# Transposing softmax weights by DMA instead of on TensorE, in a decoder layer on one core

## What was changed

ScalarE and VectorE split the weights of a unit to a high and a low fp16 part while they are still untransposed in SBUF, in one buffer `prob_s` (high and low, 1280 columns each, not doubled). SyncE then issues two DMA transposes for each unit, each of 128 x 1280 fp16 elements (320 KB) from `prob_s` into the doubled `prob_t`: the high part when ScalarE is done with it, the low part when VectorE is. The split of a unit waits for both transposes of the unit before it. The transposes on TensorE and the splits from PSUM are gone. The blocks are laid out so that blocks of one k tile lie four apart, the output products take them with that step, in five sets of three matmuls instead of four, and the loads of SyncE are put in a new order between the transposes.

```diff
+S_AT = {3: 0, 2: 4 * P, 0: 7 * P, 1: 8 * P}
+S_BANKS = ((3,), (2, 0), (1,))
-        prob_t = sb("prob_t", [P, 2, 2, S_COLS], F16)
+        prob_s = sb("prob_s", [P, 2, S_COLS], F16)
+        prob_t = sb("prob_t", [P, 2, 2, S_BLOCKS, P], F16)
...
+            def turn(g, n):
+                sp.wait_ge(p_hi, UNITS * g + n + 1)
+                sp.sem_inc(sp_passed)
+                if not (isinstance(g, int) and g == 0 and n < 2):
+                    sp.wait_ge(pv_done, UNITS * g + n - 1)
+                    sp.sem_inc(sp_passed)
+                sp.dma_start_transpose(prob_t[:, n % 2, 0, :, :], prob_s[:, 0, :]).then_inc(p_turned[n % 2], 16)
+                sp.wait_ge(p_lo, UNITS * g + n + 1)
+                sp.sem_inc(sp_passed)
+                sp.dma_start_transpose(prob_t[:, n % 2, 1, :, :], prob_s[:, 1, :]).then_inc(p_turned[n % 2], 16)
...
             def group(g, last):
-                load_wq((g, 2))
-                load_wo((g, 0))
-                load_side(g, False, 0, ctx_in[2 * g])
-                load_wq((g, 3))
-                load_wo((g, 1))
+                turn(g, 0)
+                if last:
+                    load_a(0)
+                else:
+                    load_wq((g, 4))
+                    load_up(g)
+                turn(g, 1)
+                load_wo((g, 2))
+                turn(g, 2)
                 store_ctx(g, False, 0)
                 load_side(g, False, 1, ctx_in[2 * g + 1])
...
+                turn(g, 3)
+                load_wo((g, 3))
+                turn(g, 4)
...
-                def pt_split(n, i):
...
+                def p_split(n):                       # ScalarE
+                    act.wait_ge(prob_normed, UNITS * g + n + 1)
+                    if not (first and n == 0):
+                        if n >= 1:
+                            act.wait_ge(p_turned[(n - 1) % 2], 32 * (UNITS // 2 * g + (n - 1) // 2 + 1))
+                        else:
+                            act.wait_ge(p_turned[1], 32 * (UNITS // 2 * g))
+                    split_hi(prob_s[:, 0, :], prob[:, n % 2, :], p_hi, 1.0)
...
                 for u in range(STEPS):
+                    if 1 <= u <= UNITS:
+                        p_split(u - 1)
                     if u < UNITS and not short:
                         exponentials(u)
...
+                def p_split(n):                       # VectorE, after the scores of unit u = n + 1 are read
+                    dve.wait_ge(p_hi, UNITS * g + n + 1)
+                    split_lo(prob_s[:, 1, :], prob[:, n % 2, :], prob_s[:, 0, :], p_lo, 1.0)
...
-                def turn(n, i):                       # TensorE
-                    if not (first and n == 0 and i < 2):
-                        pe.wait_ge(pt_lo, 3 * (UNITS * g + n) + (0, -1, 1)[i])
-                    at = 0
-                    for k in PT_TURNS[i]:
-                        for q in range(k, QT):
-                            ins = nc.tensor.transpose(
-                                ps[:, PT_BANK[i], at:at + P],
-                                prob[:, n % 2, S_AT[q] + k * P:S_AT[q] + (k + 1) * P], ident[:, :])
-                            at += P
-                    ins.then_inc(pt_done, 1)
...
                 def outputs(n):
-                    pe.wait_ge(pt_lo, 3 * (UNITS * g + n) + 2)
+                    pe.wait_ge(p_turned[n % 2], 32 * (UNITS // 2 * g + n // 2 + 1))
...
+                    split_product(ps[:, PV_BANK, O_AT[0]:O_AT[0] + P],
+                                  [(lambda i: v_sb[:, i, n % 2, 0, :], lambda j: prob_t[:, n % 2, j, S_AT[0] // P, :])])
+                    for k in range(QT):
+                        tiles = QT - max(k, 1)
+                        ins = split_product(ps[:, PV_BANK, 0:tiles * P],
                                             [(lambda i: v_sb[:, i, n % 2, k, :],
+                                              lambda j: prob_t[:, n % 2, j, k:k + 4 * tiles - 3:4, :])],
+                                            start=k == 0, stop=k == QT - 1)
```

More of the change, by code:

```diff
@@ L45 @@
 MASKED = -1.0e30
[L48 to L54, removed]
+S_AT = {3: 0, 2: 4 * P, 0: 7 * P, 1: 8 * P}
+S_BANKS = ((3,), (2, 0), (1,))
+S_BLOCKS = 10
+S_COLS = S_BLOCKS * P
+O_AT = {q: (QT - 1 - q) * P for q in range(QT)}
 PV_BANK = 5
@@ L202, in decoder_layer @@
         ctx_q = h_t[:, :, :, :].bitcast(BF16)
-        x_q = prob_t[:, :, 0, 0:DIM].bitcast(BF16)
+        x_q = prob_t[:, :, 0, 0:KT, :].rearrange("p a k n -> p a (k n)").bitcast(BF16)
         x_qt = q_t[:, 0:2, :, :].rearrange("p a b c -> p a (b c)").bitcast(BF16)
@@ L241, in decoder_layer @@
         inv_done = sem("inv_done")
-        pt_lo = sem("pt_lo")
+        p_lo = sem("p_lo")
         o_lo = sem("o_lo")
@@ L251, in decoder_layer @@
         exp_done = sem("exp_done")
-        pt_hi = sem("pt_hi")
+        p_hi = sem("p_hi")
         o_hi = sem("o_hi")
@@ L295, in decoder_layer @@
         scores_done = sem("scores_done")
-        pt_done = sem("pt_done")
+        p_turned = [sem(f"p_turned{n}") for n in range(2)]
         pv_done = sem("pv_done")
@@ L400, in load_up, with first_group @@
                 sp.dma_start(up_in[:, :, :, :], wup[g + 1]).then_inc(up_loaded, 16)
-            def group(g, last):
-                load_wq((g, 2))
-                load_wo((g, 0))
-                load_side(g, False, 0, ctx_in[2 * g])
-                load_wq((g, 3))
-                load_wo((g, 1))
+            def first_group():
+                turn(0, 0)
+                load_wq((0, 4))
+                load_up(0)
+                turn(0, 1)
+                load_side(0, True, 1, b_w[:, 1, :])
+                load_wo((0, 2))
+                turn(0, 2)
+                load_side(0, True, 2, b_w[:, 2, :])
+                load_wq((0, 5))
+                turn(0, 3)
+                load_side(0, True, 3, b_w[:, 3, :])
+                load_wo((0, 3))
+                turn(0, 4)
+                load_side(0, True, BT, ctx_in[0])
+                load_wq((0, 6))
+                turn(0, 5)
+                load_wo((0, 4))
+                turn(0, 6)
+                store_ctx(0, True, 0)
+                load_side(0, True, BT + 1, ctx_in[1])
+                load_wq((0, 7))
+                turn(0, 7)
+                load_wo((0, 5))
+                store_ctx(0, True, 1)
+                load_side(1, False, 0, ctx_in[2])
+            def group(g, last):
+                turn(g, 0)
[7 more added lines that the diff above has]
+                turn(g, 2)
                 store_ctx(g, False, 0)
@@ L410, in group @@
                 if last:
-                    load_a(0)
-                    load_wo((g, 2))
                     load_a(1)
-                    load_wo((g, 3))
+                else:
+                    load_wq((g, 5))
+                turn(g, 3)
+                load_wo((g, 3))
+                turn(g, 4)
+                if last:
                     load_a(2)
+                else:
+                    load_wq((g, 6))
+                turn(g, 5)
+                if last:
                     load_a(3)
                     load_ctx(0)
-                    store_ctx(g, False, 1)
+                else:
+                    load_wo((g, 4))
+                turn(g, 6)
+                store_ctx(g, False, 1)
+                if not last:
+                    load_side(g + 1, False, 0, ctx_in[2 * g + 2])
+                    load_wq((g, 7))
+                turn(g, 7)
+                if last:
                     load_ctx(1)
                 else:
[L421 to L426, removed]
+                    load_wo((g, 5))
+            for n in range(2):
+                sp.dma_start(wo_in[:, n, :], wo[n]).then_inc(wo_loaded[n], 16)
+            load_side(0, True, 0, b_w[:, 0, :])
+            for n in range(2, 4):
+                load_wq((0, n))
             first_group()
@@ L604, in o_split @@
                     split_hi(o_t[:, n // 2, 0, b * SEQ:(b + 1) * SEQ], ps[:, PV_BANK, :], o_hi, O_OUT)
-                def pt_split(n, i):
[L607 to L613, removed]
+                def p_split(n):
[3 more added lines that the diff above has]
+                            act.wait_ge(p_turned[(n - 1) % 2], 32 * (UNITS // 2 * g + (n - 1) // 2 + 1))
+                        else:
+                            act.wait_ge(p_turned[1], 32 * (UNITS // 2 * g))
+                    split_hi(prob_s[:, 0, :], prob[:, n % 2, :], p_hi, 1.0)
                 def exponentials(n):
@@ L638, in group @@
                         split_hi(up[:, 0, :, :, :], up_in[:, :, :, :], up_hi, S_W)
-                    if 1 <= u <= UNITS:
-                        pt_split(u - 1, 0)
-                        pt_split(u - 1, 1)
                     if u < UNITS:
@@ L659, in group @@
                         k_hi(1, gen_number(g, last, ("k", 1)), GEN_BANK[uses[("k", 1)] % 2])
-                    if 1 <= u <= UNITS:
-                        pt_split(u - 1, 2)
                     if u == STEPS - 1:
@@ L884, in group @@
```

(28 more changed lines are left out.)

## The computation

```python
def attn(h, Wq, Wk_down, Wv_down, Wk_up, Wv_up, Wo):
    q = (h @ Wq.T).reshape(b, s, H, D).transpose(0, 2, 1, 3)
    ...                                   # k, v from two low-rank products
    k = jnp.repeat(k, H // HK, axis=1)
    v = jnp.repeat(v, H // HK, axis=1)
    scores = jnp.einsum('bhqd,bhkd->bhqk', q, k) / sqrt(D)
    scores = jnp.where(causal, scores, -1e9)
    attn = jax.nn.softmax(scores, axis=-1)
    out = jnp.einsum('bhqk,bhkd->bhqd', attn, v)
    return out.transpose(0, 2, 1, 3).reshape(b, s, H * D) @ Wo.T
x = x + attn(layernorm(x), ...)
x = x + fake_quant(layernorm(x)) @ fake_quant(ctx)
x = x + gated_low_rank_ffn(layernorm(x))
```

## Baseline

| | before |
|---|---|
| median of 3 runs | 1232.4 us (1232.38 to 1232.5) |
| span of the profiled execution | 1233.0 us |
| TensorE (PE) busy | 1195.8 us, 97% |
| VectorE (DVE) busy | 797.5 us, 65% |
| ScalarE (ACT) busy | 476.1 us, 39% |
| GpSimd (POOL) busy | 224.6 us, 18% |
| DMA queue of SyncE | 21440 packets, 67.19 MB, 15.4% of 16 engines |

### Profiler output for the unedited kernel

One profiled execution on the slowest core, in us unless ns is written; L12 is line 12 of the kernel. 1 busy time (PEld: TensorE's weight loads), 2 busy tenths in 40 slices (PEclk: granted clock), 3 DMA queues, 4 the chain that ended last, 5 costly groups with the idle time before them and its releaser, 6 DMA issues.

```text
span 1233.0 us, 20119 instructions
## 1 busy us (share of the span) xinstructions
PE 1195.8 (97%) x7088; PEld 664.7 (54%) x7088; DVE 797.5 (65%) x1782; ACT 476.1 (39%) x1082; POOL 224.6 (18%) x310
## 2 busy tenths in 40 slices
PE   5999999999999999999999999999999999979997
PEld 4865555555555555555555555555555554445553
DVE  8747665666566656765666566656665667789873
ACT  4446630663066306620563056305630563122211
POOL 3003310330034002410231023102320231000000
PEclk9999999999999999999999999999999999989999
DMA  6102202112011201120012002200220034000001
GB/s 250 68 3 69 94 30 92 66 38 94 1 53 49 94 0 43 59 94 0 33 69 94 0 20 82 94 0 12 90 94 0 8 114 153 1 1 18 35 35 52
DMA packets 21484, 67.78 MB, mean 55 GB/s; under 512 B 2368, under 2 KB 2496, under 8 KB 21440
## 3 DMA queue, kind: packets, MB, share of 16 engines
q1 hardware_dynamic: 21440, 67.19, 15.4%
HBM read 58.80 MB, written 8.39 MB: 54 GB/s over the span
## 4 chain that ended last, share of the span: by engine, by line
PE 84%; DVE 10%; ACT 3%; issue 1%; DMA 0%; POOL 0%; DVEq 0%; ACTq 0%
PE ps L1100 74%; PE ps L1213 5%; PE ps L1339 3%; ACT prob L620 1%; DVE prob L894 1%; DVE stats L737 1%; DVE q_t L729 1%; DVE prob_t L729 1%; ACT q_t L498 1%; PE ps L1355 1%; DVE prob L753 1%; PE ps L1406 1%; DVE wq_sb L729 1%; DVE o_t L729 0%; DVE wo_sb L729 0%
## 5 line engine op out<-in xcount | busy, mean ns | idle before, releaser
L1100 PE MATMUL ps<-h_t,wq_sb 128*128 128x512 f16 x1536 | 350.6, 379 | 0.0
L1100 PE MATMUL ps<-wo_sb,o_t 128*128 128x512 f16 x1536 | 342.4, 379 | 7.3 <-DVE x_sb L866 2.3
L475 POOL TENSOR_SCALAR prob<-prob,row_inv 128x128 f32<-128x128 f32 (+3 forms) x256 | 184.3, 738 | 761.8 <-DVE row_inv L854 761.8
L620 ACT ACTIVATE prob<-prob,neg_max 128x128 f32<-128x128 f32 (+3 forms) x256 | 140.5, 549 | 314.8 <-DVE neg_max L900 314.8
L866 DVE SCALAR_TENSOR_TENSOR x_sb<-ps,x_sb 128x512 f32<-128x512 f32 x256 | 176.0, 691 | 132.7 <-PE ps L1100 132.7
L1100 PEld LDWEIGHTS ps<-wo_sb,o_t 128*128 128x128 f16 x1536 | 147.7, 98 | 191.3 <-DVE q_t L729 9.4
L1100 PEld LDWEIGHTS ps<-h_t,wq_sb 128*128 128x128 f16 x1536 | 150.3, 98 | 155.6
L729 DVE SCALAR_TENSOR_TENSOR o_t<-ps,o_t 128x512 f16<-128x512 f32 x64 | 44.2, 691 | 149.4 <-ACT o_t L498 149.4
L498 ACT ACTIVATE prob_t<-ps 128x512 f16<-128x512 f32 (+1 forms) x192 | 92.6, 517 | 120.6 <-PE ps L1213 120.6
L1100 PE MATMUL ps<-prob_t,v_sb 128*128 128x512 f16 (+3 forms) x768 | 114.8, 299 | 0.0
L1100 PE MATMUL ps<-k_t,q_t 128*128 128x384 f16 (+3 forms) x768 | 114.8, 299 | 0.0
(11 more groups left out here) (113 smaller groups left out, 968.1 us busy)
## 6 DMA issues: line engine op xcount, KB each, us to landing
wq_in<-in_wq SPq DMA_DIRECT2D x32, 512.0 KB, 6.1
wo_in<-in_wo SPq DMA_DIRECT2D x32, 512.0 KB, 4.3
side_in<-in_ctx SPq DMA_DIRECT2D x16, 512.0 KB, 4.2
x_sb<-in_x SPq DMA_DIRECT2D x8, 512.0 KB, 8.7
ctx_quantised<-side_out SPq DMA_DIRECT2D x16, 256.0 KB, 2.1
h_t<-ctx_quantised SPq DMA_DIRECT2D x2, 2048.0 KB, 8.9
out<-x_sb SPq DMA_DIRECT2D x8, 512.0 KB, 2.6
o_t<-in_wdown SPq DMA_DIRECT2D x4, 512.0 KB, 7.9
```

The costliest lines, as they stand in the source:

```text
L475: ins = nc.gpsimd.tensor_scalar(at, at, row_inv[:, u % 2, q:q + 1], S_P, ALU.mult, ALU.mult)
L620: ins = nc.scalar.activation(at, at, ACT.Exp, bias=neg_max[:, n % 2, q:q + 1], scale=SOFTMAX, accum_out=row_sum[:, n % 2, q:q + 1])
L1100: ins = nc.tensor.matmul(out_, lhs(i), rhs(j), start=start and n == 0, stop=stop and n == 3 * len(pairs) - 1)
```

## A guess before measuring

TensorE was taken to bound the attention groups. Removing its transposes saves 70 us, less a few at the first unit and the groups' ends, with other changes nearly free: 1172 us, range 1158 to 1290.

## Measured

The kernel now needs 4.1% less time.

The changed kernel takes 1182.2 us (median; 1179.5 to 1183.3) against 1232.5 us before, timed side by side: ratio 0.959, 95% interval 0.957 to 0.960. It is faster by 50.3 us; the profiled execution spans 1181.3 us.

What follows compares the result with a forecast made beforehand.

Steps and rivals of the forecast that it cites:

- The removed term: Attention groups, TensorE: ten transposes per unit (one head and batch) go, 1.09 us per unit, 64 units, 70 us in all.
- The output products in five sets instead of four: TensorE's output products: same columns, ten blocks of 128 in three passes; one more narrow width should cost almost nothing.
- The splits of VectorE and ScalarE: Attention units: three splits from PSUM are swapped for one of equal columns from SBUF, claimed neutral.
- The transfer was bounded by plain ones of 256 KB and 512 KB: DMA transposes of 320 KB, two per unit: by bytes between the 2.1 us store and the 4.2 to 6.1 us loads.
- some 5 us free for the low part: Steady step: low part issued about 3.2 us after VectorE has the scores, wanted about 8.2 us later.
- Less a few at the first unit and the groups' ends: 1172 us.: If transposes land within some 5 us, nearly all 70 us are kept except a few at these places, giving 1172 us.
- About 7 us eats the gain.: Six short steps per group: each microsecond of landing above 5 us costs each step up to one; about 7 cancels the gain.
- The strongest case for slower: Transposing transfer takes 8 us or more, the single source buffer delays every short step: about 1290 us or more; slower 0.41.

## Afterwards

### Why the prediction was right, and where it was mis-sized

**The main cause of the measured outcome.** TensorE bounded the attention groups, and the change took ten fp32 transposes per head and batch off it, 1.09 us each time. With these transposes put back on TensorE as extra work, and the rest of the change kept, a step of a group went from 8.45 to 9.54 us and the kernel from 1182.2 to 1238.3 us. The 56.1 us cover the whole gain of 50.3 us; the rest of the change made the kernel 4.3 us slower than the kernel before. The removed term was forecast as 70 us, 8.7 us for each of eight groups. The six middle groups kept 8.25 us each, so the term was right where TensorE is the bound. In the first and the last group the transposes put back added only 2.9 and 2.1 us: there other waits bounded the changed kernel.

**The output products in five sets instead of four were said to cost almost nothing.** Right: fifteen took 1.64 us, the twelve before 1.63 us. (The prediction read its 1.63 us at 653.36 to 654.99 us, where the twelve scores of the same widths run; the output products behind them took 1.63 us too.)

**The splits of VectorE and ScalarE were called neutral.** Right for their busy time, even a little cheaper: a unit's splits took ScalarE 1.44 us before and 1.27 us after, VectorE 1.70 and 1.49 us. Their new places in program order, behind the split of another weight in the first group and ahead of an output split in the last, had no price in the prediction.

**The transfer was bounded by plain ones of 256 KB and 512 KB, 2.1 to 6.1 us, with some 5 us free for the low part.** Right: it landed in 3.4 us with 4.6 us free. The 5 us were a step of 8.2 us less 3.2 us until the issue (whose two parts, 1.7 us each, add up to 3.4); the trace has 8.45 less 3.84 us. That the landing time lay on the good side was in part luck: the bounds lay on both sides of the 5 us, and no row of the kernel before had a transposing transfer. The wide range, up to 1290 us, took in both outcomes. The Trainium skill (Advanced Engine Details and Errata, X-Bar Transpose) says that "TRN2 transpose DMAs are as fast as regular DMAs". Here they were not quite: a plain copy of the same 320 KB landed in 2.5 us and took a third of the issue time. The Trainium skill (VectorE: DVE Perf Modes, The three transpose paths) puts one 128x128 bf16 block at 1309 ns by DMA and 390 ns on TensorE. In this kernel ten blocks in one transfer land in 3.4 us, and TensorE's fp32 blocks follow each other 0.109 us apart. What decided was whose time was taken, not which path is faster for a block.

**"Less a few at the first unit and the groups' ends: 1172 us."** This is the term that was mis-sized. It set aside 10 us of the 70, and 20 were lost. Half of that is the first group, which gained nothing: 128.7 us against 127.5, so 9.9 us lost. The prediction looked at when the transposes land in a steady step, and did not follow SyncE's new order in the first group. There a weight load was issued behind the low transpose, ScalarE waited 3 to 4 us for it ahead of the next split, and the loop came to 12.4 us. With only these loads moved ahead of the transposes, the first group took 118.7 us and the kernel 1173.0 us. With plain copies for the transposes and the loads left as they were, it took 124.0 us: the slower landing and issue of a transpose are a part of that loop.

The last group kept 3.8 of its 8.7 us. In its trace TensorE waits 4.3 us for VectorE's additions in three places (2.3 us before) and 1.0 us for a transpose. The step with the longest of these waits, 2.36 us, took 12.67 us at a mean granted clock of 0.87. In the kernel with the first group's loads moved, the same step with the same wait took 10.98 us at 1.00, so some 1.7 us of the loss is the clock. ScalarE's output split there stands behind its weight split, which waits 1.46 us for GpSimd. That this order is the cause of the waits is only read from the trace; no run moved it. The middle groups lost 0.45 us each, 2.7 us in all, of which 0.2 us of waiting in each of two places can be seen.

**"About 7 us eats the gain."** Too mild. With the low part sent twice, so that it landed about 7 us after its first issue, the kernel took 1284.4 us. That is 102 us lost for a gain of 50. The estimate counted up to one microsecond per extra microsecond and short step (a step without products with Wo, six in each of eight groups), which in full is already 2 x 48 = 96 us for 7 us instead of 5. To call the gain of 60 us just eaten, only two thirds of that could be paid. The six middle groups grew by 11.7 us each, nearly the full price. The first and the last grew by 15.7 and 16.9 us, at a granted clock of 0.94 and 0.93, the first partly because its loads came late behind the doubled transfer. The prediction left out that VectorE's split falls behind the next scores once the loop is late, and that the granted clock can fall after waits. The strongest case for slower was thus a real one: its condition (a transfer of 8 us or more) did not occur, but its price of 1290 us came near what 7 us cost.

### What to carry to other kernels

Work moved off the engine that bounds a kernel is worth its start-to-start time there. It pays as long as its substitute lands inside the slack of every loop that it joins, and a single source buffer makes such a loop. The free time (here 4.6 us for a 3.4 us transfer) should be read in the special stretches as well as in the steady one, above all the order in which one queue issues loads around a waiting transfer. A load issued behind a wait, and consumed ahead of the work that the wait hangs on, closes a loop that no busy share shows.

### What the runs showed of the hardware

- A DMA transpose of 128 x 1280 fp16 from SBUF to SBUF landed in 3.4 us, a plain copy in 2.5 us. It took 1312 packets against (39872 - 21440) / 128 = 144, and 1.34 to 1.40 us of SyncE's issue against 0.46 us.
- Some waits on TensorE were followed by a lower granted clock, and others as long or longer were not. After 2.95 us of idle time, fifteen output products took 3.33 us instead of 1.80, and the stretch from 118 to 130 us had a mean clock of 0.86, a mixture of the levels 2.4 and 1.2 GHz. With the first group's loads into `side_in` moved ahead of the transposes (the side loads first) the waits there were at most 1.0 us and the clock was 1.00:

The windows view of the run with the side loads first:

```profile
118.00:130.00 12.00, 10.56 (x68) 5.68 (x67) 9.85 (x20) 8.57 (x16) 6.13 (x7) 1.00 0.81 190
```

In the last group a wait of 2.36 us stands in the same place of both kernels. In the changed kernel the twelve products behind it took 4.45 us. With the side loads first they took 2.76 us. Where the low part was sent twice, a wait of 3.63 us was followed by products at their full pace of 1.81 us. The lines are of the changed kernel, of the run with the side loads first and of the run with the low part twice:

```profile
966.88 4.45 PE L1135 MATMUL ps<-wo_sb,o_t 128*128 128x512 f16 x12 [2.36 <-DVE x_sb L907]
...
958.50 2.76 PE L1135 MATMUL ps<-wo_sb,o_t 128*128 128x512 f16 x12 [2.36 <-DVE x_sb L907]
...
104.16 1.81 PE L1138 MATMUL ps<-prob_t,v_sb 128*128 128x128 f16 x15 [3.63 <-DMA prob_t<-prob_s]
```

So a part of what a wait costs can be paid after it has ended, and a wait of the same length cost 1.7 us more in one of these kernels than in the other.
